# A four-layer graph network: which engine fetches which 128-edge tiles of layers 3 and 4

**Profiler page.** How to read it: one execution, slowest core, us unless ns; L and a number is a source line. 1 busy time by engine, 2 the same in 40 slices (tenths; PEclk the granted TensorE clock), 3 DMA queues, 4 the chain that set the end, 5 groups by cost and what they waited for, 6 DMA issues and landing times.

```text
span 5172.2 us, 95601 instructions
## 1 busy us (share of the span) xinstructions
PE 3823.2 (74%) x22393; PEld 2945.0 (57%) x22393; DVE 2948.0 (57%) x9884; ACT 1575.1 (30%) x5791; POOL 3599.1 (70%) x3826
## 2 busy tenths in 40 slices
PE   3889999566666666666665588878899999999553
PEld 2345555555555555555565455445677777778443
DVE  7998876476556566666666744444444444333332
ACT  5555544433333333333343401132112222221000
POOL 5355553577777777777777477757777777777776
PEclk7799999787777777778787799989999999998655
DMA  4234444555555555555555565657222222222222
GB/s 125 71 125 134 143 146 141 146 164 165 167 167 166 165 165 167 166 166 164 166 165 165 155 203 192 201 156 246 74 55 55 55 53 54 54 54 56 57 76 55
DMA packets 334895, 672.74 MB, mean 130 GB/s; under 512 B 85000, under 2 KB 186188, under 8 KB 324860
## 3 DMA queue, kind: packets, MB, share of 16 engines
q0 software_dynamic: 152192, 362.26, 26.0%
q1 hardware_dynamic: 172524, 299.49, 17.5%
q10 hardware_dynamic: 9616, 4.86, 0.3%
HBM read 545.57 MB, written 113.38 MB: 127 GB/s over the span
## 4 chain that ended last, share of the span: by engine, by line
POOL 32%; PE 31%; issue 13%; DVE 10%; SPq 7%; DMA 3%; ACT 2%; DVEq 1%; ACTq 0%; POOLq 0%
POOL rows L1627 26%; PE ps L2853 6%; POOL third L1627 6%; PE ps L2760 6%; PE ps L2748 5%; SPq L1548 4%; PE ps L2811 4%; PE ps L2838 3%; DVE tmp L2147 2%; PE ps L2818 1%; SPq L1544 1%; PE ps L2697 1%; DVE oneh L2056 1%; DVE turned_words L2148 1%; PE ps L2769 1%
## 5 line engine op out<-in xcount | busy, mean ns | idle before, releaser
L1627 POOL DMA_INDIRECT rows<-tab_rel,third x1169 | 1159.5, 992 | 356.7 <-issue 347.8
L1627 POOL DMA_INDIRECT rows<-tab_hp,idx_src x1092 | 1055.9, 967 | 338.9 <-issue 326.3
L1627 POOL DMA_INDIRECT rows<-tab_h,idx_src x790 | 772.2, 978 | 539.0 <-PE ps L2818 274.7
L2876 PE MATMUL ps<-third 128*128 128x128 f32 x3126 | 592.0, 348 | 677.6 <-DVE third L2177 676.8
L2876 PEld LDWEIGHTS ps<-third 128*128 128x128 f32 x3126 | 508.2, 247 | 751.4 <-DVE third L2177 751.2
L1878 ACT ACTIVATE turned_words<-turned_words 128x128 f32<-128x128 f32 x1563 | 463.2, 297 | 1205.6 <-DVE turned_words L2192 1180.1
L2853 PE MATMUL ps<-third,h 128*128 128x385 bf16 (+1 forms) x3626 | 741.7, 335 | 44.5 <-DMA h<-cnt_d 24.3
L2811 PE MATMUL ps<-oneh,rows 128*128 128x128 f32 x2406 | 393.6, 316 | 233.5 <-DMA rows<-tab_rel,third 105.1
L2853 PEld LDWEIGHTS ps<-third,h 128*128 128x128 bf16 x3626 | 351.4, 100 | 292.7 <-issue 27.6
L2811 PEld LDWEIGHTS ps<-oneh,rows 128*128 128x128 f32 x2406 | 348.3, 222 | 291.2 <-issue 152.7
L1627 POOL DMA_INDIRECT third<-tab_hp,idx_src x432 | 415.5, 962 | 133.3 <-issue 129.6
(11 more groups left out here) (306 smaller groups left out, 5683.3 us busy)
## 6 DMA issues: line engine op xcount, KB each, us to landing
third<-dst_flat SPq DMA_DIRECT2D x390, 256.0 KB
third<-tab_hp SPq DMA_DIRECT2D x3712, 1.0 KB
cnt_d<-h SPq DMA_DIRECT2D x37, 1568.0 KB
h<-cnt_d SPq DMA_DIRECT2D x37, 1568.0 KB
key<-tab_rel SPq DMA_DIRECT2D x3328, 0.5 KB
tab_rel<-third SPq DMA_DIRECT2D x49, 512.0 KB, 3.2
third<-tab_hp ACTq DMA_DIRECT2D x1408, 1.0 KB
rows<-tab_rel,third POOLq DMA_INDIRECT x1169
```

What stands on the lines that cost most here:

```text
L1627: pool.indirect_dma_start(out=to[:, t, 0:n], out_offset=None, in_=table[:, :], in_offset=bass.IndirectOffsetOnAxis(ap=idx[:, col:col + 1], ...
L2876: last = pe.matmul(ps_t[sl][:, t * P:(t + 1) * P], onehT[:, sl, t * P:(t + 1) * P], pwin[:, st["v"] % 2, :], start=True, stop=True)
```

**Old kernel.**

- time, median of 3: 5175.71 us (5175.34 to 5176.03)
- the profiled execution: 5174.34 us, its span 5172.2 us
- TensorE matmul busy: 3823.2 us, 74%
- VectorE busy: 2948.0 us, 57%
- ScalarE busy: 1575.1 us, 30%
- GpSimd busy: 3599.1 us, 70%
- the chain that ended last: GpSimd 32%, TensorE 31%, issue 13%, VectorE 10%, SyncE's queue 7%
- mean granted TensorE clock: 0.851

**Task.**

```python
h = maximum(layernorm(x), 0)
x = x + concat(h, segment_mean(h[src], dst)) @ W0.T + b0                         # layer 1
h = maximum(layernorm(x), 0)
theta = h[dst] - h[src]
w = sigmoid(relu(theta @ W1 + b1) @ W2 + b2)
x = x + segment_sum(w * theta, dst) + indegree * (h @ W4 + b4)                   # layer 2
h = maximum(layernorm(x), 0)
mean = segment_mean(relu(h @ Wp.T + bp)[src], dst)
o = elu(mean @ Wl.T + bl + h @ Wr.T)
x = x + h + o / norm(o)                                                          # layer 3
h = maximum(layernorm(x), 0)
msg = einsum("ni,rio->rno", h, weight)[edge_type, src] * edge_weight             # 8 relations
x = x + segment_sum(msg, dst) + h @ loop_weight                                  # layer 4
```

**Patch.** ScalarE fetches 17 single tiles of layer 4 instead of 8, and 5 of layer 3, which had none. It fetches 8 rows in each turn of the group instead of 4, in two bursts of four: one at the start of the turn, one about half-way through the turn's dense steps. A row of layer 3's table has 768 bytes, one of layer 4's 512. The indices of layer 3's single tiles are loaded at the start of layer 2 by SyncE (45 loads there instead of 40) and made into byte offsets by VectorE there; at the end of layer 3 SyncE loads 43 rows of indices instead of 34. ScalarE also waits for layer 3's table at the start of that layer, and ScalarE and SyncE wait for layer 3's last copies at the start of layer 4.

```diff
-SINGLES = {1: (("sp", 14, 13, 12, 0), ("act", 39, 33, 4, 2)), 3: (("sp", 14, 11, 12, 0), ("act", 42, 33, 4, 4))}
+SINGLES = {1: (("sp", 14, 13, 12, 0, 1), ("act", 39, 33, 4, 2, 1)), 2: (("act", 19, 16, 4, 2, 2),), 3: (("sp", 14, 11, 12, 0, 1), ("act", 23, 16, 4, 4, 2))}
...
+        single_at[2, "act"] = [key[:, CH * P + k * 2 * P:CH * P + k * 2 * P + 3 * P // 2].bitcast(BF16) for k in range(2)]
+        idx_words = key[:, 2 * CH * P:2 * CH * P + P].bitcast(I32)
+        idx_single = {1: idx_words[0:64, :], 2: idx_words[64:128, :], 3: idx_words[0:64, :]}
...
-            def single_rows(g):
+            def single_rows(g, burst=0):
                 for who in singles:
-                    load, lead = pace[who]
+                    load, lead, bursts = pace[who]
+                    if burst >= bursts:
+                        continue
                     for j, at in enumerate(singles[who]):
-                        r0 = (g - (at - lead + (-P // load) - 1)) * load
+                        r0 = ((g - (at - lead + (-P // (load * bursts)) - 1)) * bursts + burst) * load
...
                 credit += per_turn
+                second = layer in SINGLES
                 while credit > 0:
                     cost = next(pack_steps, None)
...
                     credit -= cost
+                    if second and credit < per_turn / 2:
+                        single_rows(g0 + turn, 1)
+                        second = False
+                if second:
+                    single_rows(g0 + turn, 1)
...
-                    for k, g in enumerate(single_groups[1]):
-                        t = g * TPG + TPG - 1
-                        sp.dma_start(idx_single[1][k:k + 1, :], ins["src"][t * P:(t + 1) * P].rearrange("(o e) -> o e", o=1)
-                                     ).then_inc(s_rowidx.handle, 16)
+                    for layer in (1, 2):
+                        for k, g in enumerate(single_groups[layer]):
+                            t = g * TPG + TPG - 1
+                            sp.dma_start(idx_single[layer][k:k + 1, :], ins["src"][t * P:(t + 1) * P].rearrange("(o e) -> o e", o=1)
+                                         ).then_inc(s_rowidx.handle, 16)
                 elif kind == "edges_begin" and st["layer"] == 3:
...
+                    for k in range(2):
+                        sp.wait_ge(s_moved[2, "act"][k].handle, s_moved[2, "act"][k].value)
...
-                    size = 4 * table.shape[1]
+                    size = (2 if layer == 2 else 4) * table.shape[1]
...
+                    if st["layer"] == 2:
+                        act.wait_ge(s_tabh.handle, st["tabh"])
+                    if st["layer"] == 3:
+                        for k in range(2):
+                            act.wait_ge(s_moved[2, "act"][k].handle, s_moved[2, "act"][k].value)
...
-                    act.dma_start((rows_hp if layer == 1 else rows_at)[sl][:, st["t"], 0:tables[layer][0].shape[1]],
+                    act.dma_start((rows_h3, rows_hp, rows_h3, rows_at)[layer][sl][:, st["t"], 0:tables[layer][0].shape[1]],
...
-                    layer = st["layer"]
-                    n = len(single_groups[layer])
-                    dve.wait_ge(s_rowidx.handle, 16 * sum(len(single_groups[k]) for k in SINGLES if k <= layer))
-                    shift = (4 * tables[layer][0].shape[1]).bit_length() - 1
-                    assert 4 * tables[layer][0].shape[1] == 1 << shift
-                    v = idx_single[layer][0:n, :].bitcast(U32)
-                    dve.tensor_scalar(v, v, shift, None, ALU.logical_shift_left).then_inc(s_rowoff.handle, 1)
+                    some = (1, 2) if st["layer"] == 1 else (3,)
+                    dve.wait_ge(s_rowidx.handle, 16 * sum(len(single_groups[k]) for k in SINGLES if k <= some[-1]))
+                    for layer in some:
+                        v = idx_single[layer][0:len(single_groups[layer]), :].bitcast(U32)
+                        if layer == 2:
+                            dve.tensor_scalar(v, v, float(6 * P), None, ALU.mult).then_inc(s_rowoff.handle, 1)
+                        else:
+                            shift = (4 * tables[layer][0].shape[1]).bit_length() - 1
+                            assert 4 * tables[layer][0].shape[1] == 1 << shift
+                            dve.tensor_scalar(v, v, shift, None, ALU.logical_shift_left).then_inc(s_rowoff.handle, 1)
```

More of the change, by code:

```diff
@@ L280, in gnn_program @@
             single_at[3, who] = [key[:, CH * P + (2 * n + k) * P:CH * P + (2 * n + k + 1) * P] for k in range(2)]
-        idx_single = {1: key[:, 2 * CH * P:2 * CH * P + P].bitcast(I32), 3: key[:, 2 * CH * P:2 * CH * P + P].bitcast(I32)}
+        single_at[2, "act"] = [key[:, CH * P + k * 2 * P:CH * P + k * 2 * P + 3 * P // 2].bitcast(BF16) for k in range(2)]
+        idx_words = key[:, 2 * CH * P:2 * CH * P + P].bitcast(I32)
+        idx_single = {1: idx_words[0:64, :], 2: idx_words[64:128, :], 3: idx_words[0:64, :]}
         assert nth <= CH * P
@@ L382, in gnn_program @@
         s_rowoff = sem("s_rowoff")
-        s_moved = {(layer, who): [sem(f"s_moved{layer}{who}{k}") for k in range(2)] for layer in SINGLES for who, *_ in SINGLES[layer]}
-        s_single = {(layer, who): [sem(f"s_single{layer}{who}{k}") for k in range(2)] for layer in SINGLES for who, *_ in SINGLES[layer]}
+        s_moved = {(layer, who): [sem(f"s_moved{layer}{who}{k}") for k in range(2)] for layer in (1, 3) for who, *_ in SINGLES[layer]}
+        s_moved[2, "act"] = s_moved[1, "act"]
+        s_single = {(layer, who): [sem(f"s_single{layer}{who}{k}") for k in range(2)] for layer in (1, 3) for who, *_ in SINGLES[layer]}
+        s_single[2, "act"] = s_single[1, "act"]
         s_key3 = sem("s_key3")
@@ L864, in plan_edges @@
             singles, pace, single_of, single_full, n_moved = {}, {}, {}, {}, {}
-            for who, first, step, load, lead in SINGLES.get(layer, ()):
+            for who, first, step, load, lead, bursts in SINGLES.get(layer, ()):
                 singles[who] = list(range(g0 + first, ng - 8, step))
-                pace[who] = load, lead
+                pace[who] = load, lead, bursts
                 single_of.update((g, (who, j)) for j, g in enumerate(singles[who]))
-            def single_rows(g):
+            def single_rows(g, burst=0):
                 for who in singles:
-                    load, lead = pace[who]
+                    load, lead, bursts = pace[who]
+                    if burst >= bursts:
+                        continue
                     for j, at in enumerate(singles[who]):
-                        r0 = (g - (at - lead + (-P // load) - 1)) * load
+                        r0 = ((g - (at - lead + (-P // (load * bursts)) - 1)) * bursts + burst) * load
                         if 0 <= r0 < P:
@@ L882, in single_rows @@
                                                              offsets=s_rowoff.value if r0 == 0 else 0)))
-                        if lead and g == at - lead:
+                        if lead and g == at - lead and burst == 0:
                             single_copy(at)
@@ L1204, in plan_edges @@
                     single_rows(g0 + turn)
-                    if turn == 1:
-                        plan.append(("single_offsets", dict(layer=layer, at=s_rowoff.up())))
+                    if turn == 1 and layer != 2:
+                        plan.append(("single_offsets", dict(layer=layer, at=s_rowoff.up(2 if layer == 1 else 1))))
                 for behind, step in steps:
@@ L1418, in gnn_program @@
                 row_at_single[layer, who] = len(single_groups[layer])
-                single_groups[layer] += range((0, 0, 0, HEAD_END)[layer] + first, ng - 8, step)
+                single_groups[layer] += range((0, 0, npg, HEAD_END)[layer] + first, ng - 8, step)
         def sync_program(sp):
@@ L1554, in sync_program @@
                         sp.wait_ge(st["free"][0].handle, st["free"][1])
-                    sp.dma_start((rows_hp if layer == 1 else rows_at)[sl][:, st["t"], 0:tables[layer][0].shape[1]],
+                    sp.dma_start((rows_h3, rows_hp, rows_h3, rows_at)[layer][sl][:, st["t"], 0:tables[layer][0].shape[1]],
                                  single_at[layer, st["who"]][j % 2]).then_inc(s_moved[layer, st["who"]][j % 2].handle, 16)
```

**Forecast.** The prediction took GpSimd's indirect fetches to set the pace of layers 3 and 4. Its terms, -11.7 - 6.3 + 6.0 + 1 + 2 = -9, gave 5166.7 us; it predicted 5166.5 us, 8 in 10 between 5156 and 5183 us.

**Outcome.** Change in run time: -0.2%.

| | before | after |
|---|---|---|
| median | 5176.42 us (24 runs) | 5165.78 us (24 runs) |
| lowest to highest | 5172.22 to 5183.02 | 5158.68 to 5172.01 |
| ratio after / before | | 0.998, 95% interval 0.9974 to 0.9986 |
| span of the profiled execution | 5172.2 us | 5165.8 us |

The change makes the kernel 10.6 us faster; by the interval 7 to 14 us. The next fences show the trace of the changed kernel, in the order of the earlier trace rows. First the fetches of layers 3 and 4 and, between them, those from the node table `tab_pb`, which layer 4 needs for its own dense part. The columns are ns min/median/max, then first and last start in us.

The account below looks back on a forecast made before the run.

Parts of the forecast that it names:

- Nine fetches fewer in layer 4: Layer 4, GpSimd's indirect fetches: 9 fewer at 1.297 us each were to save 11.7 us.
- Five fetches fewer in layer 3: Layer 3, GpSimd's indirect fetches: 5 fewer at 1.264 us each were to save 6.3 us.
- Nine more index loads: Before layer 4, SyncE's queue: they delay the relation weights, and so TensorE's start on the table, by 6.0 us.
- Five more index loads at the start of layer 2: Start of layer 2: the added index loads were put at a cost of 1 us.
- ScalarE holds evictions: Layer 4's dense part: nearly full ScalarE makes some evictions up to a burst later; 2 us allowed.
- The slower outcome, evictions that fill the ten slots: Layer 4's dense turns: held evictions cost 52 us, slots absorb about 30; end near 5189 us; slower by over 0.2%: 0.20.

**Why the prediction came true, and where its reasons did not.**

The prediction said 5166.5 us (5156 to 5183), 9 us less than before; measured were 5165.8 us, 10.6 us less. The main cause: GpSimd's indirect fetches, started back to back, set the length of layers 3 and 4, and the change takes 14 of them away; about a third of that is given back by nine more index loads in SyncE's queue, which hold up stores that GpSimd waits for. By the stretches of six traces layer 3 got 6.3 us shorter and layer 4 11.2, and the wait between them 6.1 us longer, 11.4 us less in all; the median fell by 10.6, with 7 to 14 in its interval.

- **Nine fetches fewer in layer 4, 11.7 us.** Right. The four traces with 1160 fetches have a mean of 1502.7 us from first to last, two with 1169 have 1513.9, 11.2 more. (A third with 1169, on a chip where a fetch took 947 ns instead of 944, has 1518.4.)
- **Five fetches fewer in layer 3, 6.3 us.** Right, 501.9 against 495.6 us. The first pair of profiles showed 500.3 and 498.1 us, only 2.2 less, and made me think that TensorE, which ends the layer, held the rest. In the changed kernel's profile TensorE did end late, 5.3 us after the last fetch had started; but three other traces with 390 fetches have 2.1 to 3.3 us there, and two with 395 have 2.4 and 5.6, so this looks like scatter between profiles and not like the change. From the first fetch to the last, 390 took 492.0 to 492.8 us and 395 took 497.8 and 497.9. With only layer 3's five tiles moved to ScalarE the kernel was 3.8 us faster (0 to 9).
- **Nine more index loads, 6.0 us given back.** The size was right, the way was not. The prediction let the loads put back the relation weights, and with them TensorE, which builds the table of relations, and the whole kernel. TensorE did begin the table later, 37.5 us after SyncE's first load instead of 32.2, but that isn't what the time hangs on. The step that failed is the path: with the weights loaded first, TensorE began the table 9 us earlier after the end of layer 3 than in the changed kernel, and the kernel took 10.8 us less than before, as the changed one (10.6). What waits at the end of the loads is GpSimd, for the 13 stores of the node table that stand behind them in the same queue: 40.35 us before, 46.52 after, 40.76 with the nine loads moved behind those stores, and that kernel took 5160.8 us, 13.2 less than before. I had taken TensorE because its row showed the largest wait for the weights and it is the busiest engine there; but GpSimd has 116 fetches to start from that table, 145.5 us in one piece, and then goes straight on into layer 4. With 18 more index loads, whose indices nothing uses, added to the kernel before, it became 10 us slower (5 to 15). That the size came out was luck of this queue: the weights and the stores stand behind the same nine loads, so both are put back by about the same time. The Trainium skill says in "DMA: Bandwidth & Descriptors", section "Issuing engines are not separate DMA queues", that starting DMAs on several engines only saves "the time on the sequencer it takes to initiate the DMA, which is usually small relative to the DMA itself". That time is what the change trades, and here it is not small: a fetch occupies GpSimd for 1.25 us (0.94 and a gap of 0.30), while the last fetch of the kernel before started at 5160.45 and TensorE, which waited for its rows, at 5163.41, 3.0 us later. An index load takes 0.64 us of SyncE's queue. Both are on the path.
- **Five more index loads at the start of layer 2, 1 us.** Not shown. From layer 2's first fetch, which starts 1.6 us after the first of these loads with 40 of them as with 45, to layer 3's first fetch it took 1982.5 to 1984.5 us in the four kernels with the five loads and 1981.8 to 1986.7 in the three without. Layer 3's first fetch did come later on the clock, at 2959.6 to 2961.6 against 2957.3 and 2958.2 in the two others with the same fetch times, 2.6 us in the mean. But that difference is there already at layer 2's first fetch (976.0 to 977.4 against 971.5 and 975.5); its cause stays open. Counted in, it makes the sum of the stretches 8.8 us less instead of 11.4.
- **ScalarE holds evictions, 2 us.** Evictions were held, but no cost at the end shows. In the dense part, 3700 to 4700, TensorE waited for ScalarE's evictions 28.4 to 29.5 us in the four kernels where ScalarE fetches 17 tiles, and 20.8 to 21.1 us in the three where it fetches 8. TensorE was busy 952.35 us of these 1000 before and 950.25 after, at the full clock (1.00, 2.4 GHz) in both, and GpSimd's fetches stayed 1.30 us apart. After the dense part ScalarE's eight rows a turn left TensorE waiting 73.9 us for copies, against 1.0 before; there TensorE had about half its time free (83.7 of 160 us busy), so this wait did not reach the end either.
- **The slower outcome, evictions that fill the ten slots.** It did not come: GpSimd waited for TensorE's scatter 8.5 us in 28 waits of 0.3 us in layer 4, 8.9 us in 29 before.

**What to carry to other kernels.**

Where one engine issues without a gap, count its instructions: each one taken away is worth its issue period (here 1.25 to 1.3 us), as long as the engine that takes it over has issue time left, and that time is missing from its busy share. Look also at the setup that the moved work brings: nine small loads in an in-order queue cost 6 us because stores that the busiest issuer waits for stood behind them. And ask of each wait in such a stretch which engine has the unbroken run to the end; the longest wait on the busiest engine need not be the one that counts. A part of a few us is not to be read from one pair of profiles, and a trace from another chip does not belong in the same mean.

**What the runs showed of the hardware.**

- A load that gathers one 4-byte index from each of 128 partitions' rows took SyncE's queue 0.64 us (18 in 11.48 us), where a contiguous load of a tile's 128 indices took 0.25 us, started 0.30 us apart, in the trace before (40 at the start of layer 2).
- GpSimd's indirect fetches kept a median of 944 to 946 ns and a gap of 0.30 us, in the six traces apart from that on the other chip, for rows of 512 and 768 bytes, with 8 to 17 single tiles fetched beside them by ScalarE; the added row fetches did not slow them.
- The same stretch of the same fetches moved by several us from profile to profile (layer 3 with 390 fetches: 494.1 to 498.1 us).
- Chips differ: the kernel before had medians of 5176.4 and 5174.1 us in two comparisons and 5184.3 in the third, on another chip. There a fetch of GpSimd's took 947 to 949 ns in the median instead of 944 to 946. Three ns on each of the kernel's 3599 fetches would be 10.8 us, an estimate from these two figures.
